# Attention and Toeplitz-convolution kernel: one attend group per channel, Q and K evicted straight to rounded high halves, and another order of steps

### What is the reference?

```python
# layer 0: x is (1, 64, 256, 256), H = 8, Hd = 32
q = (msa @ Wq + bq).reshape(B, N, L, H, Hd)
k = (msa @ Wk + bk).reshape(B, N, L, H, Hd)
v = (msa @ Wv + bv).reshape(B, N, L, H, Hd)
scores = jnp.einsum('bnihd,bnjhd->bnhij', q, k) / jnp.sqrt(jnp.float32(Hd))
scores = scores + jnp.transpose(pair @ Wpb + bpb, (0, 3, 1, 2))[:, None]
attn = jax.nn.softmax(scores, axis=-1)
attn_out = jnp.einsum('bnhij,bnjhd->bnihd', attn, v).reshape(B, N, L, D)
x = msa + attn_out @ Wo + bo
x = (x - mean(x)) * rsqrt(var(x) + EPS) * gamma + beta
# layers 1, 2, 3: hx, hy are small sine networks times a decay, one pair of filters per channel
k = einsum('ijk,imk->ijmk', hx, hy)
y = irfft2(rfft2(x, (2L, 2L)) * rfft2(k, (2L, 2L)) / (2L), (2L, 2L))[..., :L, :L]
x = y + x * bias[:, None, None]
```

### What was edited?

- One `attend(n)` takes all eight heads in one group of matmuls; `attend(n, 0)` and `attend(n, 1)` with their separate waits go. V, the attention output's eviction and its low half wait for that one group.
- The fp32 tile `QK` goes. The weights of Q are scaled once at the start; ScalarE evicts Q and K from PSUM with the bias straight to the rounded high half in `QKS`, and VectorE makes the low half by one `scalar_tensor_tensor` of 128x256 per half from PSUM and the high half, four for a channel, where it did two copies and two subtractions of 128x512 in SBUF. The PSUM banks of Q and K are so held until the low halves are made, and the waits of `values` and of the second convolution's first product are on these.
- The lists of all five engines have another order. GpSimd's list keeps its pieces (the normalisations 5 to 7 and the Toeplitz splits move by one or two places), and the DMA queue's list is moved to fit; both are left out below.

```diff
-                pe.wait_ge(k_ready, 2 * n + 2)
+                pe.wait_ge(qks_step, 4 * n + 4)
...
-            def attend(n, q):
-                if not exists(n):
-                    return
-                pe.wait_ge(pt_even, 4 * n + (2 * q + 2))
-                pe.wait_ge(pt_odd, 4 * n + (2 * q + 2))
-                if q == 0:
-                    pe.wait_ge(v_ready, n + 1)
-                    wait(pe, res_done, n)
-                else:
-                    pe.wait_ge(ao_low, 2 * n + 1)
-                for j in range(B):
-                    for c in range(4):
-                        h = 4 * q + c
-                        last = nc.tensor.matmul(A_bank[1][32 * c:32 * c + 32, q * L:(q + 1) * L],
-                                                V[:, j, HD * h:HD * (h + 1)], PT[:, h, j, :],
-                                                start=(j == 0), stop=(j == B - 1))
+            def attend(n):
+                if not exists(n):
+                    return
+                pe.wait_ge(pt_even, 4 * n + 4)
+                pe.wait_ge(pt_odd, 4 * n + 4)
+                pe.wait_ge(v_ready, n + 1)
+                wait(pe, res_done, n)
+                for q in range(Q):
+                    for j in range(B):
+                        for c in range(4):
+                            h = 4 * q + c
+                            last = nc.tensor.matmul(A_bank[1][32 * c:32 * c + 32, q * L:(q + 1) * L],
+                                                    V[:, j, HD * h:HD * (h + 1)], PT[:, h, j, :],
+                                                    start=(j == 0), stop=(j == B - 1))
                 last.then_inc(av_done, 1)
...
-                        last_q = 2 * m + 8
-                        pe.wait_ge(q_ready, min(last_q, 2 * N) if isinstance(m, int) else last_q)
+                        last_q = 4 * m + 14
+                        pe.wait_ge(qks_step, min(last_q, 4 * N) if isinstance(m, int) else last_q)
...
             def step(n):
+                transposes(n - 2, 7)
+                conv(n - 3, 0, 0)
+                scores(n - 1, 2)
+                scores(n - 1, 3)
+                attend(n - 2)
+                scores(n - 1, 4)
+                scores(n - 1, 5)
                 if begins(n, 2):
                     next_q(n)
-                scores(n - 1, 4)
+                conv(n - 3, 0, 1)
                 if begins(n, 1):
                     next_k(n)
                 transposes(n - 1, 0)
-                scores(n - 1, 5)
+                transposes(n - 1, 1)
                 conv(n - 3, 1, 0)
-                transposes(n - 1, 1)
                 scores(n - 1, 6)
                 project_out(n - 2)
                 transposes(n - 1, 2)
                 conv(n - 3, 1, 1)
-                if begins(n, 1):
-                    values(n)
                 scores(n - 1, 7)
                 transposes(n - 1, 3)
                 transposes(n - 1, 4)
                 conv(n - 3, 2, 0)
-                attend(n - 1, 0)
                 transposes(n - 1, 5)
+                if begins(n, 1):
+                    values(n)
+                conv(n - 3, 2, 1)
+                scores(n, 0)
                 transposes(n - 1, 6)
-                conv(n - 3, 2, 1)
-                transposes(n - 1, 7)
-                scores(n, 0)
-                conv(n - 2, 0, 0)
                 scores(n, 1)
-                attend(n - 1, 1)
-                scores(n, 2)
-                scores(n, 3)
-                conv(n - 2, 0, 1)
 
             over_channels(pe, step, 0, 3)
...
-                wait(act, qks_step, 4 * n - 2)
+                for c in range(4):
+                    wait(act, stack_loaded[c], 64 * n)
                 for q in range(Q):
-                    nc.scalar.activation(QK[:, 0, q, :], C_bank[0][:, q * L:(q + 1) * L], ACT.Identity,
-                                         bias=bq_scaled[:, q:q + 1], scale=SCALE).then_inc(q_ready, 1)
+                    nc.scalar.activation(QKS[:, 0, q, :], C_bank[0][:, q * L:(q + 1) * L], ACT.Identity,
+                                         bias=bq_scaled[:, q:q + 1]).then_inc(q_ready, 1)
 
             def copy_k(n):
                 act.wait_ge(k_done, n + 1)
-                wait(act, qks_step, 4 * n)
                 for q in range(Q):
-                    nc.scalar.activation(QK[:, 1, q, :], A_bank[0][:, q * L:(q + 1) * L], ACT.Identity,
+                    nc.scalar.activation(QKS[:, 2, q, :], A_bank[0][:, q * L:(q + 1) * L], ACT.Identity,
                                          bias=bcol_sb[:, 1, q:q + 1]).then_inc(k_ready, 1)
...
-                wait(act, av_done, 2 * n)
+                wait(act, av_done, n)
...
-                act.wait_ge(av_done, 2 * n + (q + 1))
+                act.wait_ge(av_done, n + 1)
...
+                copy_pt(n - 3, 4)
+                copy_pt(n - 3, 5)
+                copy_pt(n - 3, 6)
+                exps(n - 2, 0)
+                exps(n - 2, 1)
+                copy_u(n - 4, 0)
+                exps(n - 2, 2)
+                exps(n - 2, 3)
+                copy_v(n - 2)
+                if begins(n - 1, 1):
+                    copy_q(n - 1)
+                copy_ao(n - 3, 0)
+                copy_ao(n - 3, 1)
+                if begins(n - 1, 1):
+                    copy_k(n - 1)
+                exps(n - 2, 4)
+                copy_pt(n - 2, 0)
+                copy_u(n - 4, 1)
+                exps(n - 2, 5)
+                exps(n - 2, 6)
+                copy_pt(n - 2, 2)
+                copy_pt(n - 2, 3)
+                exps(n - 2, 7)
+                copy_u(n - 4, 2)
+
+            over_channels(act, step, -1, 4)
...
+            nc.vector.tensor_scalar_mul(W[:, 0, :, :].rearrange("p k d -> p (k d)"),
+                                        W[:, 0, :, :].rearrange("p k d -> p (k d)"), SCALE).then_inc(wq_scaled, 1)
+            dve.wait_ge(wq_scaled, 1)
...
-            def split_high(n, which, ready):
-
-                if not exists(n):
-                    return
+            def split_low(n, which):
+
+                if not exists(n):
+                    return
+                ready, psum = ((q_ready, C_bank[0]), (k_ready, A_bank[0]))[which]
                 dve.wait_ge(ready, 2 * n + 2)
-                if which == 0:
-                    for c in range(4):
-                        wait(dve, stack_loaded[c], 64 * n)
-                nc.vector.tensor_copy(QKS[:, 2 * which, :, :].rearrange(flat_ql),
-                                      QK[:, which, :, :].rearrange(flat_ql)).then_inc(qks_step, 1)
-
-            def split_low(n, which):
-                if not exists(n):
-                    return
-                dve.wait_ge(qks_step, 4 * n + (2 * which + 1))
-                nc.vector.tensor_tensor(QKS[:, 2 * which + 1, :, :].rearrange(flat_ql),
-                                        QK[:, which, :, :].rearrange(flat_ql),
-                                        QKS[:, 2 * which, :, :].bitcast(fp32).rearrange(flat_ql),
-                                        ALU.subtract).then_inc(qks_step, 1)
-
-            split_high(0, 0, q_ready)
+                for q in range(Q):
+                    bias = bcol_sb[:, 1, q:q + 1] if which else bq_scaled[:, q:q + 1]
+                    nc.vector.scalar_tensor_tensor(QKS[:, 2 * which + 1, q, :], psum[:, q * L:(q + 1) * L], bias,
+                                                   QKS[:, 2 * which, q, :].bitcast(fp32), ALU.add, ALU.subtract)\
+                        .then_inc(qks_step, 1)
+
+            dve.wait_ge(bq_ready, 1)
             split_low(0, 0)
-            split_high(0, 1, k_ready)
             split_low(0, 1)
...
-                dve.wait_ge(ao_high, 2 * n + (q + 1))
+                dve.wait_ge(ao_high, 2 * n + 2)
...
+                maxima(n + 2, 3)
+                image_low(n, 0)
+                inverse(n + 2, 1)
+                inverse(n + 2, 2)
+                maxima(n + 2, 4)
+                maxima(n + 2, 5)
+                inverse(n + 2, 3)
+                image(n, 0)
+                if begins(n + 3, 1):
+                    split_low(n + 3, 0)
+                attention_low(n + 1, 0)
+                attention_low(n + 1, 1)
+                if begins(n + 3, 1):
+                    split_low(n + 3, 1)
+                copy_pt(n + 2, 1)
+                maxima(n + 2, 6)
+                image_low(n, 1)
+                inverse(n + 2, 4)
+                residual(n + 1)
+                inverse(n + 2, 5)
+                statistics(n + 1)
+                image(n, 1)
+                maxima(n + 2, 7)
+                inverse(n + 2, 6)
+                centre(n + 1)
+                inverse(n + 2, 7)
+                image_low(n, 2)
+                normalised(n + 1)
+                maxima(n + 3, 0)
+                maxima(n + 3, 1)
+                copy_pt(n + 2, 7)
+                image(n, 2)
+                inverse(n + 3, 0)
+                maxima(n + 3, 2)
+
+            over_channels(dve, step, 3, 0)
```

(91 more changed lines are left out.)

### Where does the old version spend its time?

One profiled execution on the slowest core, in us unless ns is written; L12 is line 12 of the kernel. 1 busy time (PEld: TensorE's weight loads), 2 busy tenths in 40 slices (PEclk: granted clock), 3 DMA queues, 4 the chain that ended last, 5 costly groups with the idle time before them and its releaser, 6 DMA issues.

```text
span 1482.7 us, 46410 instructions
## 1 busy us (share of the span) xinstructions
PE 1393.0 (94%) x11952; PEld 1233.5 (83%) x11952; DVE 1192.3 (80%) x4129; ACT 1032.2 (70%) x3303; POOL 1061.4 (72%) x1733
## 2 busy tenths in 40 slices
PE   4545899999999999999999999999999999999997
PEld 1203799999999999999999999999999999999986
DVE  3302788888888888888888888888888888888884
ACT  1215777777777777777777877777777777777772
POOL 0001677878778887878778787787877888787874
PEclk8857999999999999999999999999999999999999
DMA  9888688778887888888888888988888898988883
GB/s 355 346 297 222 142 188 182 171 177 176 186 174 172 178 175 184 174 171 181 181 184 168 175 178 176 186 171 178 176 180 180 171 180 175 185 172 172 181 168 65
DMA packets 187237, 276.10 MB, mean 186 GB/s; under 512 B 24145, under 2 KB 126417, under 8 KB 185169
## 3 DMA queue, kind: packets, MB, share of 16 engines
q1 hardware_dynamic: 184672, 272.13, 82.4%
q10 hardware_dynamic: 2544, 3.74, 0.8%
HBM read 122.09 MB, written 19.46 MB: 95 GB/s over the span
## 4 chain that ended last, share of the span: by engine, by line
PE 90%; DMA 6%; SPq 1%; issue 1%; DVE 1%; ACT 0%; POOL 0%; ACTq 0%; DVEq 0%; POOLq 0%
PE T_bank L436 15%; PE C_bank L200 11%; PE C_bank L210 9%; PE S_bank L412 9%; PE A_bank L453 8%; PE A_bank L465 6%; PE A_bank L424 6%; PE A_bank L231 6%; PE C_bank L202 6%; PE C_bank L231 6%; PE C_bank L215 6%; DMA pair_sb<-in_pairT 6%; PE A_bank L387 1%; PE C_bank L387 1%; SPq L242 1%
## 5 line engine op out<-in xcount | busy, mean ns | idle before, releaser
L920 POOL TENSOR_SCALAR PR<-PR,inv_sum 128x256 f32<-128x256 f32 x1024 | 545.9, 547 | 326.1 <-DVE inv_sum L778 317.2
L612 ACT ACTIVATE PR<-PR,neg_max 128x256 f32<-128x256 f32 x1024 | 511.4, 507 | 9.2 <-DVE neg_max L769 9.2
L769 DVE CUSTOM_DVE_ANT_0 PR<-S_bank,PB 128x256 f32<-128x256 f32 x1024 | 385.1, 417 | 164.9 <-PE S_bank L412 93.1
L436 PE MATMUL T_bank<-ident_sb,PR 128*128 128x128 f32 x2048 | 291.2, 275 | 3.5 <-POOL PR L920 3.5
L626 ACT COPY PT<-T_bank 128x512 f32<-128x512 f32 x384 | 213.6, 591 | 108.3 <-PE T_bank L436 103.2
L210 PE MATMUL C_bank<-TYS,US 128*128 128x256 f32 x1152 | 264.2, 318 | 2.9 <-ACT U L641 2.9
L436 PEld LDWEIGHTS T_bank<-ident_sb,PR 128*128 128x128 f32 x2048 | 230.2, 141 | 31.2 <-POOL PR L920 29.9
L412 PE MATMUL S_bank<-STACK 128*128 128x256 f32 x1024 | 224.5, 311 | 11.5 <-DVE neg_max L769 8.4
L200 PE MATMUL C_bank<-TP,X 128*128 128x256 f32 x768 | 230.6, 382 | 4.1 <-issue 2.3
L640 ACT CAST US<-C_bank 128x256 fp32r<-128x256 f32 x192 | 71.2, 371 | 207.7 <-PE C_bank L202 207.7
L612 ACT ACTIVATION_READ_ACCUMULATOR PR<-PR,neg_max 128x1 f32 x1024 | 198.8, 194 | 0.0
(11 more groups left out here) (64 smaller groups left out, 2352.2 us busy)
## 6 DMA issues: line engine op xcount, KB each, us to landing
STACK<-QKS SPq DMA_DIRECT2D x1016, 128.0 KB, 3.2
TP<-filters_dram SPq DMA_DIRECT2D x192, 256.0 KB, 4.9
pair_sb<-in_pairT SPq DMA_DIRECT2D x16, 2048.0 KB, 10.0
XT<-in_xT SPq DMA_DIRECT2D x64, 256.0 KB, 3.5
XR<-in_x SPq DMA_DIRECT2D x64, 256.0 KB, 3.9
out<-OUT SPq DMA_DIRECT2D x64, 256.0 KB, 4.8
pb_dram<-pb_stage ACTq DMA_DIRECT2D x64, 32.0 KB
W<-in_w SPq DMA_DIRECT2D x4, 256.0 KB, 12.9
```

The costliest lines, as they stand in the source:

```text
L436: last = nc.tensor.transpose(T_bank[h % 2][:, j * L + b * P:j * L + (b + 1) * P], PR[:, h, b, j * P:(j + 1) * P], ident_sb[:, :])
L612: nc.scalar.activation(PR[:, h, b, :], PR[:, h, b, :], ACT.Exp, bias=neg_max[:, h, b:b + 1], scale=-1.0, accum_out=row_sum[:, h, b:b + 1]) ...
L769: nc.vector.tensor_tensor_reduce(out=PR[:, h, b, :], in0=S_bank[h % 2][:, b * L:(b + 1) * L], in1=PB[:, h, b, :], scale=-1.0, scalar=3.0e3 ...
L920: nc.gpsimd.tensor_scalar(PR[:, h, b, :], PR[:, h, b, :], inv_sum[:, h, b:b + 1], 1.0, ALU.mult, ALU.mult).then_inc(norm_done, 1)
```

### How fast was the old version?

| | before |
|---|---|
| median of 3 runs | 1482.87 us (1480.96 to 1488.83) |
| the profiled execution's own time | 1484.51 us |
| span in its profile | 1482.7 us |
| TensorE matmul busy | 1393.0 us (94%) |
| VectorE busy | 1192.3 us (80%) |
| GpSimd busy | 1061.4 us (72%) |
| ScalarE busy | 1032.2 us (70%) |
| granted TensorE clock, mean | 0.972 |

### Did it help?

The kernel needs nearly the same time, 0.29% less.

The changed kernel takes 1478.78 us (median of 20 runs, 1474.47 to 1482.75), the kernel before in the same series 1483.2 us (20 runs, 1480.28 to 1488.83). The ratio is 0.9971, with a 95% interval of 0.9963 to 0.9979: 4.4 us less, faster beyond the uncertainty, but within half a per cent. Forecast were 1472 us.

What follows compares the result with a forecast made beforehand. TensorE was taken to bound the kernel: 10 to 19 us gained by one group less, about 0.05 us a channel off for the order, start and tail unchanged, about -11 us in sum: 1472 us, range 1454 to 1490.

Steps and rivals of the forecast that it cites:

- TensorE's list alone counts: Steady state: TensorE is busy throughout, so only its list's cost per channel counts, unless the new order makes it wait.
- A group less is worth 0.15 to 0.3 us: TensorE: one group of 32-column matmuls goes with its entry and exit, saving 0.15 to 0.3 us a channel.
- About 0.05 us a channel for the order: Ahead of the second and third convolutions' first products, less TensorE work covers VectorE's eviction: about 0.05 us a channel lost.
- The freed VectorE time is worth nothing by itself: VectorE's lighter work on Q and K gains nothing by itself, as it has 2.5 us of slack per stretch.
- The strongest way to a slower time: Third convolution's first product waits 0.5 us a channel for VectorE's eviction, queued behind residual and statistics; ends near 1495 us.
- the 10 to 19 us of gain: Saving on TensorE from one group less, 0.15 to 0.3 us a channel, over 64 channels.

### Why the gain was less than half of what was forecast

The change gave a ratio of 0.9971 (0.9963 to 0.9979), 4.4 us; forecast were 11 us. **The main cause of the outcome:** one group of 32-column matmuls less gives TensorE 0.29 us back in each channel, and the new order takes 0.175 us of it away, because TensorE waits ahead of the third convolution's first product for VectorE's eviction of the second convolution. A channel went from 20.720 to 20.633 us. With that wait removed by half of V's projection put in its place, it took 20.460 us and the kernel 1467.68 us, a ratio of 0.991 (0.9893 to 0.9926). With half of the eviction left out and nothing moved, a channel took 20.447 us.

- **"TensorE's list alone counts": right.** VectorE was busy 58 us and GpSimd 83 us less over the launch (1192.3 to 1134.3, 1061.4 to 978.0), and the kernel took only 4.4 us less. A piece on another engine counted only where TensorE waited for it, which the forecast allowed for.
- **"A group less is worth 0.15 to 0.3 us": right, at the upper end.** 0.137 us lie within the group (two of 1.00 us, one of 1.86) and 0.150 us behind it. With the group cut in two again in the changed kernel the time rose to 1502.98 us, a ratio of 1.0132 (1.0116 to 1.0149) to the kernel before.
- **"About 0.05 us a channel for the order": this step failed.** The forecast named two places where VectorE's eviction has to hide behind TensorE's work, but the price was guessed and not worked out. Ahead of the second convolution's first product nothing was lost (1308 ns before, 1310 after); ahead of the third's it was 0.175 us. Its reason, V's projection moved away, holds for that second place only: at the first it is Q's projection and the scores of heads 4 and 5 that moved. The chain of the kernel before has the whole round in its last channels, where nothing hides it:

```profile
1461.31 0.13 PE C_bank L210
1461.44 0.03 issue
1461.47 0.76 DVE X L746
1462.23 0.14 issue
1462.36 0.67 PE C_bank L200 x2
```

  From the end of the product at 1461.44 it is 0.92 us to TensorE's first matmul, and this pair takes 0.67 us instead of 0.43: 1.16 us have to be covered. The first hand-over is shorter there than in the steady state. At us 702 of the same trace the product ends at 702.71 (chain), and VectorE begins at 702.86 (timeline), 0.15 us later instead of 0.03:

```profile
702.59 0.12 PE C_bank L210
702.71 1.41 PE A_bank L424 x12
```
```profile
702.86 0.75 DVE L746 SCALAR_TENSOR_TENSOR X<-X,cbias_sb,C_bank 128x512 f32<-128x512 f32 x1
```

  With this hand-over 1.28 us have to be covered. The new list has scores (0.24) and eight transposes (0.87) there, 1.11 us; the old one had V's projection (1.41) as well. So the trace of before already says that it falls short by 0.17 us, and the changed kernel, where VectorE also began 0.15 us after the product's end, waited 0.175 us. With 0.175 instead of 0.05 us in the sum, and the upper end of the gain, 0.29 - 0.175 us over some 61 channels is 7 us. What is left to the measured 4 to 5 us is mostly the projections of Q, K, V and the output, which took 36 ns a channel more.
- **"The freed VectorE time is worth nothing by itself": right, but the route that frees it was not harmless.** In the old order the direct route of Q and K alone made the kernel slower, 1493.75 us and a ratio of 1.0072 (1.0056 to 1.0089), though VectorE had 1.1 us less to do in a channel: the second convolution's first product had to wait for Q's bank (1422 instead of 1308 ns). In the changed kernel it takes 1310 ns, so the new order hides this cost, of which the forecast had said nothing.
- **The strongest way to a slower time** was said to be a wait ahead of the third convolution's first product by 0.5 us, with the eviction queued behind residual and statistics. The place was right; the mechanism was not, as VectorE was idle when the product ended, and the size was a third. Its 1495 us also take the upper end of the gain: 0.5 us over 64 channels are 32 us, and against the 10 to 19 us of gain that ends between 1496 and 1505 us.
- **What the order itself did.** The single group in the old order took 1540.12 us, a ratio of 1.0388 (1.037 to 1.0405): TensorE came too early for heads that GpSimd had still to normalise, by 1.13 us a channel. So at that place the group's gain could not be had without a new order, and a comparison of the parts by themselves (57.6 and 11.2 us slower) says nothing of their sum (4.4 us faster).

The Trainium skill, "TensorEngine Tiling (Array Packing)", section "Tiling Modes", states that a change of the tiling mode drains TensorE. The trace agrees: the matmuls of 128 columns behind the 32-column group took 0.15 us (eight transposes, 1.02 instead of 0.87) or 0.20 us (four score matmuls, 0.67 instead of 0.47) longer.

Open: the projections of Q, K, V and the output took 36 ns a channel more in the changed kernel, without a wait that the profile shows. Nor does a run have the new order with the old route of Q and K, so what the route is worth there is not known.

### What carries over to other kernels?

Group narrow-column matmuls, but look first at what the group that goes was hiding: here, in the old order, it hid 1.13 us of waiting for other engines. When pieces move in the list of the bounding engine, take each product that waits for an eviction, add the eviction, the hand-over to it as it is in the steady state (0.15 us here, 0.03 in the tail), the hand-over back and the slower first matmuls, and compare that with the pieces left in between; here such a sum was 0.17 us short, and TensorE waited 0.175 us in every channel. A place that is too tight can often be mended by cutting a long independent piece in two, half for each of two evictions.

### What was not expected of the hardware?

- Matmuls of the same shape and operands ran at unlike rates in kernels that differ in the order of the work around them, with a granted clock of 1.00 throughout. The twelve matmuls of K's projection took 1367 ns before, 1395 after, and 1420 with V's projection cut in two; those of Q took 1365, 1389 and 1362 ns. In the changed kernel these are means of two values that take turns from channel to channel, 1370 and 1420 ns for K, 1415 and 1362 for Q; in the other two every channel has the same. No run tells why.
- GpSimd's instructions are the same in both kernels, and it was busy 83 us less. Its 1024 normalisations took 502 instead of 547 ns each, its 128 additions to `XR` 742 instead of 1024 ns. With the direct route of Q and K alone in the old order they took 507 and 729 ns, with the single group alone 532 and 1024. So it is the old route of Q and K beside which the additions took longer; by what way, no run shows.
- Entry and exit of a group of 32-column matmuls come to 0.29 us of TensorE time by the change itself, and to 0.33 us where the group was cut in two.
